# Landmark attention: score tiles of the first four head pairs over three single PSUM banks, pseudo-inverse over two

## The edit

The tiles of half 0 are split by the half e of the partitions of the table (one bank each). The halves go round the banks 6, 7 and 2, and each has an exponential of its own, of 128x512; a tile's scores now wait for all halves but the last of those before. The semaphore counts follow. The pseudo-inverse gives up bank 2: its steps alternate between banks 0 and 1, and the third product of a step waits until the first product has been copied out of the bank that both use. The tiles of half 1 stay as they were.

```diff
--- before.py
+++ after.py
@@ -356,8 +356,9 @@
         HALF_UNITS = 16 + 1
         UNITS = 2 * HALF_UNITS
         HALF_EXPS = NT // 2 + 1
-        EXPS = 2 * HALF_EXPS
+        EXPS = 3 * HALF_EXPS
         PVS = NT // 4 + 1
+        TILE_BANKS = (6, 7, 2)
         PAIR_BANKS = (3, 6)
         LM_BANK = (2, 6)
 
@@ -784,18 +785,32 @@
                 act.wait_ge(S["xt_ps"], b + 1)
                 act.activation(xt, pinv_bank(0), ACT.Copy).then_inc(S["xt_sb"], 1)
 
-            def exp_tiles(b, i, m):
-
-                if i == 0 and m == 0 and not first(b):
+            def exp_halves(b, m):
+
+                if m == 0 and not first(b):
                     act.wait_ge(S["ud_pe"], past(2 * C9 * b))
-                act.wait_ge(S["s3_pe"], EXPS * b + HALF_EXPS * i + m + 1)
-                bank = PAIR_BANKS[m % 2] if i else 6
+                for e in range(2):
+                    act.wait_ge(S["s3_pe"], EXPS * b + 2 * m + e + 1)
+                    bank = ps[:, TILE_BANKS[(2 * m + e) % 3], :]
+                    if m == NT // 2:
+                        act.activation(p3x[:, 0, 256 * e:256 * e + 256], bank[:, 0:256], ACT.Exp).then_inc(S["s3_exp"], 1)
+                        continue
+                    if m % 2 == 0 and m >= 4 and e == 0:
+                        act.wait_ge(S["pv3_pe"], 2 * PVS * b + m // 2 - 1)
+                    a = 2 * m % 8
+                    act.activation(p3[:, a:a + 2, 256 * e:256 * e + 256], bank.rearrange("p (n c) -> p n c", n=2),
+                                   ACT.Exp).then_inc(S["s3_exp"], 1)
+
+            def exp_tiles(b, m):
+
+                act.wait_ge(S["s3_pe"], EXPS * b + 2 * HALF_EXPS + m + 1)
+                bank = PAIR_BANKS[m % 2]
                 if m == NT // 2:
-                    act.activation(p3x[:, i, :].rearrange("p (e c) -> p e c", e=2), ps[:, bank:bank + 2, 0:256],
+                    act.activation(p3x[:, 1, :].rearrange("p (e c) -> p e c", e=2), ps[:, bank:bank + 2, 0:256],
                                    ACT.Exp).then_inc(S["s3_exp"], 1)
                     return
-                if m % 2 == 0 and (i or m >= 4):
-                    act.wait_ge(S["pv3_pe"], 2 * PVS * b + (m // 2 - 1 if i == 0 else 7 + m // 2 if m < 4 else PVS + m // 2 - 1))
+                if m % 2 == 0:
+                    act.wait_ge(S["pv3_pe"], 2 * PVS * b + (7 + m // 2 if m < 4 else PVS + m // 2 - 1))
                 a = 2 * m % 8
                 act.activation(p3[:, a:a + 2, :].rearrange("p n (e c) -> p e n c", e=2),
                                ps[:, bank:bank + 2, :].rearrange("p e (n c) -> p e n c", n=2), ACT.Exp).then_inc(S["s3_exp"], 1)
@@ -811,24 +826,29 @@
 
                 for kind, *what in plan():
                     if kind == "tiles":
-                        exp_tiles(b, *what)
+                        i, m = what
+                        if i == 0:
+                            exp_halves(b, m)
+                        else:
+                            exp_tiles(b, m)
                     elif kind == "next batch" and not last:
                         deviations(b + 1)
                     elif kind == "pinv":
                         s, k = what
+                        here, other = k % 2, 1 - k % 2
                         if s == "init":
                             copy(ym, 0, 1.0)
                             copy(yt, 1, 1.0)
                         elif s == "square":
-                            copy(y2t, 0, 1.0)
+                            copy(y2t, here, 1.0)
                         elif s == "poly":
                             pe[0] += 1
                         elif k < ITERS - 1:
-                            copy(ym, 0, 0.25)
-                            copy(yt, 1, 0.25)
-                            copy(vt, 2, 0.25)
+                            copy(ym, here, 0.25)
+                            copy(yt, other, 0.25)
+                            copy(vt, here, 0.25)
                         else:
-                            copy(vt, 2, 0.25)
+                            copy(vt, here, 0.25)
                 assert done[0] == PI_ACT and pe[0] == PI_PE, (done, pe)
 
             def group(b, k, g, pp, w):
@@ -1132,7 +1152,7 @@
                         elif s == "poly":
                             dve.wait_ge(S["pi_pe"], PI_PE * b + pe[0] + 1)
                             dve.wait_ge(S["pi_dve"], PI_DVE * b + dve_n[0])
-                            dve.tensor_tensor(qm, pinv_bank(1), ylin, ALU.add).then_inc(S["pi_dve"], 1)
+                            dve.tensor_tensor(qm, pinv_bank(1 - k % 2), ylin, ALU.add).then_inc(S["pi_dve"], 1)
                             dve_n[0] += 1
                         pe[0] += {"init": 2, "square": 1, "poly": 1, "next": 3 if k < ITERS - 1 else 1}[s]
                         act_n[0] += {"init": 2, "square": 1, "poly": 0, "next": 3 if k < ITERS - 1 else 1}[s]
@@ -1589,32 +1609,42 @@
 
                 def scores3(n, i, e, bank):
                     r = half_rows(e)
-                    o = ps[:, bank + e, 256 * (n % 2):256 * (n % 2) + 256]
+                    o = ps[:, bank, 256 * (n % 2):256 * (n % 2) + 256]
                     ins = pe.matmul(o, coef_t[r, 128 * n:128 * n + 128], g3[r, 256 * i:256 * i + 256],
                                     start=True, stop=n < NT)
                     if n == NT:
                         ins = pe.matmul(o, qk_xt[:, 2 + i, :], half_of(ql_bd, i, e), start=False, stop=True)
                     return ins
 
-                def tiles(i, m):
+                def halves(m):
+
                     if m == 0:
-                        pe.wait_ge(S["g3_shift"], 2 * b + i + 1)
+                        pe.wait_ge(S["g3_shift"], 2 * b + 1)
+                        pe.wait_ge(S["g_ready"], 2 * b + 2)
                     else:
-                        pe.wait_ge(S["s3_exp"], EXPS * b + HALF_EXPS * i + m - (1 if i else 0))
-                    bank = PAIR_BANKS[m % 2] if i else 6
-                    if m < NT // 2:
-                        for n in (2 * m, 2 * m + 1):
-                            for e in range(2):
-                                ins = scores3(n, i, e, bank)
+                        pe.wait_ge(S["s3_exp"], EXPS * b + 2 * m - 1)
+                    banks = [TILE_BANKS[(2 * m + e) % 3] for e in range(2)]
+                    for n in (2 * m, 2 * m + 1) if m < NT // 2 else (NT,):
+                        for e in range(2):
+                            ins = scores3(n, 0, e, banks[e])
+                            if n == min(2 * m + 1, NT):
+                                ins.then_inc(S["s3_pe"], 1)
+
+                def tiles(m):
+                    if m == 0:
+                        pe.wait_ge(S["g3_shift"], 2 * b + 2)
                     else:
+                        pe.wait_ge(S["s3_exp"], EXPS * b + 2 * HALF_EXPS + m - 1)
+                    bank = PAIR_BANKS[m % 2]
+                    for n in (2 * m, 2 * m + 1) if m < NT // 2 else (NT,):
                         for e in range(2):
-                            ins = scores3(NT, i, e, bank)
+                            ins = scores3(n, 1, e, bank + e)
                     ins.then_inc(S["s3_pe"], 1)
 
                 def weighted(i, g):
                     if i == 1 and g == 0:
                         pe.wait_ge(S["c3_sb"], 2 * b + 1)
-                    pe.wait_ge(S["s3_exp"], EXPS * b + HALF_EXPS * i + 2 * g + 2)
+                    pe.wait_ge(S["s3_exp"], EXPS * b + (2 * HALF_EXPS + 2 * g + 2 if i else 4 * g + 4))
                     for q in range(4):
                         n = 4 * g + q
                         ins = pe.matmul(ps[32 * q:32 * q + 32, 5, :], cf[:, n, :], p3[:, n % 8, :], start=g == 0,
@@ -1622,7 +1652,7 @@
                     ins.then_inc(S["pv3_pe"], 1)
 
                 def weighted_text(i):
-                    pe.wait_ge(S["s3_exp"], EXPS * b + HALF_EXPS * (i + 1))
+                    pe.wait_ge(S["s3_exp"], EXPS * b + (3 if i else 2) * HALF_EXPS)
                     pe.matmul(ps[0:32, 5, :], cf[:, NT, :], p3x[:, i, :], start=False, stop=True,
                               skip_group_check=True).then_inc(S["pv3_pe"], 1)
 
@@ -1645,23 +1675,22 @@
                         dve_n[0] += 1
                     elif s == "square":
                         copied(act_n[0] - (k > 0))
-                        product(0, ym, yt)
+                        product(k % 2, ym, yt)
                         act_n[0] += 1
                     elif s == "poly":
                         copied(act_n[0])
                         pe.wait_ge(S["pi_dve"], PI_DVE * b + dve_n[0])
-                        product(1, y2t, y7)
+                        product(1 - k % 2, y2t, y7)
                         dve_n[0] += 1
                     else:
                         pe.wait_ge(S["pi_dve"], PI_DVE * b + dve_n[0])
-                        if k == 0:
-                            pe.wait_ge(S["g_ready"], 2 * b + 2)
                         if k < ITERS - 1:
```

(13 more changed lines are left out.)

## The computation

```python
def _layernorm(x, axis=-1, eps=1e-05): ...

def _L0_attn_ref(hidden_states, Wqkv, bqkv, Wout, bout):    # HEADS = 16, NUM_LANDMARKS = 64, PINV_ITERS = 6
    def _moore_penrose_pinv(x, num_iters):
        I = jnp.eye(m, dtype=x.dtype)
        V = x
        for _ in range(num_iters):
            KV = x @ V
            V = 0.25 * V @ (13.0 * I - KV @ (15.0 * I - KV @ (7.0 * I - KV)))
        return V
    qkv = hidden_states @ Wqkv + bqkv
    q, k, v = (to_heads(q), to_heads(k), to_heads(v))       # 16 heads of 16
    q = q * scale
    q_l = q.reshape(b, h, m, l, dh).mean(axis=3)            # 64 landmarks, each the mean of 66 tokens
    k_l = k.reshape(b, h, m, l, dh).mean(axis=3)
    attn1 = softmax(q @ k_l^T); attn2 = softmax(q_l @ k_l^T); attn3 = softmax(q_l @ k^T)
    attn2_inv = _moore_penrose_pinv(attn2, PINV_ITERS)
    out = attn1 @ (attn2_inv @ (attn3 @ v))
    out = out.transpose(0, 2, 1, 3).reshape(b, n, d)
    return out @ Wout + bout

h = _L0_tok_ref(x, L0_tok_kernel, L0_tok_bias)               # 4096 tokens of each of 4 batches
h = jnp.concatenate([h, txt], axis=1)                        # and 128 tokens of text
h = h + _L0_attn_ref(_layernorm(h), Wqkv, bqkv, Wout, bout)
h = h + _L0_ffn_ref(_layernorm(h), expert_weights, ...)      # 8 low-rank experts, 2 for each token
```

## Baseline

| what | before |
|---|---|
| median of 3 runs | 1119.5 us (1116.01 to 1120.82) |
| the profiled execution | 1126.27 us, span 1123.4 us, granted clock 0.931 |
| TensorE busy (PE) | 947.6 us, 84% |
| VectorE busy (DVE) | 706.2 us, 63% |
| ScalarE busy (ACT) | 509.9 us, 45% |
| GpSimd busy (POOL) | 247.4 us, 22% |
| exponentials of the tiles, L800, x128 | 126.6 us, 1023 ns each |
| products of the pseudo-inverse, L1633, x3840 | 136.7 us, 228 ns each |

### Its profile

The page is one execution under the profiler, slowest core; times in us unless marked ns, Lnnn a source line. Parts: engine busy times, 40 slices in busy tenths (PEclk is TensorE's granted clock), DMA queues, the critical chain, the costliest instruction groups (busy, mean ns, idle before and its releaser), DMA issues.

```text
span 1123.4 us, 23208 instructions
## 1 busy us (share of the span) xinstructions
PE 947.6 (84%) x10044; PEld 512.1 (46%) x10044; DVE 706.2 (63%) x1115; ACT 509.9 (45%) x831; POOL 247.4 (22%) x349
## 2 busy tenths in 40 slices
PE   3568898999787887998778979989999967887998
PEld 1346442345563422345545323456666645532345
DVE  7878634885685348875966378842323396636984
ACT  1034564564335555552345645533333323563553
POOL 6514000000550000003750004603545220001220
PEclk9588998999888989999789989999999999997999
DMA  8000000001200001013030003334666310001342
GB/s 339 6 1 2 2 1 1 38 39 57 87 2 2 2 1 38 39 57 106 2 95 2 1 1 120 143 121 144 216 206 200 139 42 3 3 1 38 116 138 80
DMA packets 27919, 73.89 MB, mean 66 GB/s; under 512 B 5285, under 2 KB 6569, under 8 KB 27690
## 3 DMA queue, kind: packets, MB, share of 16 engines
q1 hardware_dynamic: 19754, 48.29, 11.8%
q0 software_dynamic: 8064, 24.13, 6.8%
HBM read 36.22 MB, written 36.18 MB: 64 GB/s over the span
## 4 chain that ended last, share of the span: by engine, by line
PE 52%; DVE 20%; issue 5%; ACT 4%; DMA 1%; POOL 0%; SPq 0%; DVEq 0%; ACTq 0%
PE ps L1800 7%; PE ps L1633 7%; DVE arena L1168 5%; DVE m3part L1091 4%; PE ps L1903 4%; PE ps L1919 4%; PE ps L1620 3%; PE ps L1780 3%; PE ps L1784 3%; PE ps L1593 2%; PE ps L1731 2%; ACT prob L800 2%; PE ps L1586 2%; PE ps L1763 2%; DVE r_all L1192 2%
## 5 line engine op out<-in xcount | busy, mean ns | idle before, releaser
L1168 DVE TENSOR_REDUCE arena<-ps 128x16 bf16<-128x1024 f32 x132 | 161.0, 1220 | 88.5 <-PE ps L1731 78.4
L1091 DVE TENSOR_REDUCE m3part<-ps 128x2 f32<-128x1024 f32 x128 | 154.3, 1221 | 59.3 <-PE ps L1586 59.2
L842 ACT ACTIVATE prob<-ps 128x512 f32<-128x512 f32 (+1 forms) x288 | 147.8, 560 | 60.5 <-PE ps L1763 54.7
L800 ACT ACTIVATE prob<-ps 128x1024 f32<-128x1024 f32 x128 | 126.6, 1023 | 74.8 <-PE ps L1593 74.6
L1633 PE MATMUL ps<-arena 64*64 64x64 f32 x3840 | 136.7, 228 | 6.5 <-DVE arena L1135 3.1
L1633 PEld LDWEIGHTS ps<-arena 64*64 64x64 f32 x3840 | 125.9, 142 | 29.5 <-issue 12.7
L809 ACT ACTIVATE arena<-ps 128x512 f32<-128x512 f32 x96 | 56.9, 596 | 90.0 <-PE ps L1633 89.0
L464 POOL TENSOR_TENSOR arena<-xb,sb_const 128x512 f32<-128x512 f32 x7 | 7.7, 1097 | 390.9 <-DMA xb<-x 390.7
L902 ACT ACTIVATE prob<-ps 128x512 f32<-128x512 f32 x96 | 52.0, 595 | 81.2 <-PE ps L1903 81.2
L1586 PE MATMUL ps<-coef_t,g 64*128 64x512 bf16 x256 | 52.1, 425 | 41.0 <-DVE m3part L1091 34.9
L855 ACT ACTIVATE out_sb<-ps 128x512 f32<-128x512 f32 x64 | 38.2, 597 | 95.2 <-PE ps L1800 95.2
(11 more groups left out here) (293 smaller groups left out, 1427.9 us busy)
## 6 DMA issues: line engine op xcount, KB each, us to landing
out<-out_sb SPq DMA_DIRECT2D x32, 512.0 KB, 2.7
rows_dram<-o_even SPq DMA_DIRECT2D x12, 512.0 KB, 8.2
y_dram<-prob SPq DMA_DIRECT2D x12, 512.0 KB, 3.3
arena<-out SPq DMA_DIRECT2D x6, 512.0 KB, 5.3
ql_bd<-rows_dram SPq DMA_DIRECT2D x6, 512.0 KB, 5.4
kl_bd<-rows_dram SPq DMA_DIRECT2D x6, 512.0 KB, 5.5
arena<-out SPq DMA_DIRECT2D x8, 256.0 KB, 2.9
out<-arena SPq DMA_DIRECT2D x8, 256.0 KB, 2.0
```

The source lines that it names most:

```text
L800: act.activation(p3[:, a:a + 2, :].rearrange("p n (e c) -> p e n c", e=2), ps[:, bank:bank + 2, :].rearrange("p e (n c) -> p e n c", n=2), ...
L842: act.activation(p1[:, g, pp, 0:w], ps[:, 2 + pp % 2, 0:w], ACT.Exp).then_inc(S["p1_ready"], 1)
L1091: ins = dve.tensor_reduce(m3part[:, p:p + 2, u % CH], ps[:, bank:bank + 2, :], AX.X, ALU.max)
L1168: dve.tensor_reduce(halves[:, :, MAXROW:MAXROW + 8], ps[:, 0:2, :].rearrange("p a (h c) -> p a h c", c=LM), AX.X, ALU.max).then_inc(S["s1m ...
```

## On the chip

Run time stayed within half a per cent, down by 0.45%.

With the change the kernel took 1113.34 us (median of 9 runs, 1111.47 to 1114.6), and the kernel before, run beside it, 1116.87 us (9 runs, 1113.42 to 1121.11). The ratio is 0.9955, with a 95% interval of 0.9935 to 0.9974: 0.45% faster, which is 5.0 us of 1116.87, between 2.9 and 7.3 us.

What follows compares the result with a forecast made beforehand. The mixed part was taken as TensorE's own work in fixed order, with gaps. Shorter exponential waits, 1.2 to 1.5 us in each of four batches (5 to 6 us), plus 1 us for the clock, gave 1113 us, between 1106 and 1119.

Steps and rivals of the forecast that it cites:

- The chances: Whole kernel: faster by over 0.5% was given 0.51, within 0.5% 0.39, slower 0.10.
- term for the clock: Mixed part: shorter gaps may keep TensorE's clock up, up to 2 us more per batch; 1 us counted in all.
- Start of the mixed part: Second tile's scores start some 0.4 us earlier, the third's about 1.0 us earlier in all, per batch.
- The last tile: One more wait for an exponential, near the end of the mixed part, shortens by some 0.4 us.
- The reduction's waits stand as they are: After the first gaps, TensorE's waits for VectorE's reduction, 4.9 us, stay; what is won is kept but does not grow.
- the 5 to 6 us of the prediction: Gain from shorter waits for exponentials in the mixed parts: 1.2 to 1.5 us in each of four batches.
- The pseudo-inverse on two banks: A step's third product must wait for the first one's copy; it just fits, so nothing was counted.
- The feared stall: Pseudo-inverse: copies stand behind two longer exponentials, third product stalls up to 0.5 us in 20 steps; kernel takes 1127 us.
- ScalarE's 0.17 us per pair of halves: 17 pairs of halves cost ScalarE about 0.17 us more each, against its 15.5 us of idle time.

## Review

### Why the prediction was right, and where it was not

The main cause: scores of a tile no longer wait for the whole exponential of the tile before, but only for all halves except the last, and the third bank is what allows it. The change took 1113.34 us against 1116.87 us for the kernel before beside it, 0.9955 of its time. With the exponentials halved but only two banks and full waits, the kernel took 1121.13 us, 1.0026 of the time before (1118.83 us beside it). With the third bank kept and the full wait put back for the second and third tile of each batch alone it took 1122.83 us, 1.0041 of the time before (1118.29 us beside it), and 1114.39 us, 0.9979, with the full wait put back for all later tiles instead. Whether two banks would do, if the scores of each half waited for its own bank alone, was not tested. (The mixed part, below, is the stretch of some 46 us in each of the four batches in which these tiles run.)

- **The time.** 1113 us, between 1106 and 1119, was forecast from a time before of 1119.5 us; 1113.34 us was measured. The kernel before measured lower beside it, 1116.87 us, so the gain is 3.5 us by the medians and 5.0 us by the ratio of 0.9955, where 6.5 us were forecast. The chances leaned to faster by over 0.5%; it was 0.45%, just on the other side of that line. That the sum came so close is in part luck: its term for the clock was too small for what the profile shows, and the timed gain held less than the profile's, for a reason that was only partly found.
- **Start of the mixed part: about 1.0 us per batch was forecast for the second and third tile.** It held within 0.2 us. In the second batch the time from the first tile's scores to the third's fell from 4.58 us (339.11 to 343.69) to 3.71 us (333.33 to 337.04), 0.87 us. Where no table load stood in the way (the second batch of two kernels, without and with the change, in which the load was moved ahead), waits of 0.96 and 0.76 us became 0.53 and 0.40 us.
- **The last tile: 0.4 us was forecast.** It held within 0.3 us: full waits for all tiles but the first three made the mixed parts 0.6 to 0.7 us longer than with the change (43.02 against 42.43 us in the first batch), and the only wait for an exponential that came back in that batch was the last tile's, 0.59 us. In between, early starts were worth nothing, since VectorE's reduction ended last there.
- **"The reduction's waits stand as they are".** This step was a little off. In the first and fourth batch a fifth wait for the reduction appeared and took back 0.5 us of the 1.6 us won (4.8 to 5.3 us in the first). What the dependency is worth at equal clock is 1.36 us a batch where the table load was moved ahead (43.84 us without the change, 42.48 us with it), and 1.2 and 1.1 us in the second and third batch, where it was not. Four batches give 5.0 to 5.4 us, an estimate from these: the 5 to 6 us of the prediction.
- **The clock: 1 us was counted for the whole kernel.** This term was mis-sized: in the profiled executions the clock gave some 3.6 us (3.7 and 2.6 us won in the first and fourth batch, less 1.36 us each for the waits). They show two kinds of batch. In the first the table load is done before the mixed part, and the fourth has none; there the clock went from 0.93 and 0.96 to 1.00 and TensorE's busy time fell by 2.65 and 1.65 us. In the second and third, the table load of 1.28 us lies in the first gap; the gap was still 1.81 us, the clock stayed at 0.93, and nothing came. The prediction read the second batch alone, where the load is, and took it for all four. The timed executions do not settle whether the clock rose as often in them: their granted clock was 0.943 on average with the change (9 runs), and 0.939 and 0.944 for the kernel before (26 and 19 runs on two chips), while full clock in these two parts would raise it by an estimated 0.004 (0.07 and 0.04 over 42 us each of 1112). The Trainium skill, ScalarE: Activation LUTs, What ACT_TABLE_LOAD costs, gives a load about 1283 ns, and this trace agrees, with 1.28 us each. It adds a drain of about 1380 ns to every switch of the set; of that this trace shows nothing on the path, as the exponential began at 340.88 us, 0.02 us behind the load that ran from 339.58 us, and TensorE's wait was 1.34 us longer than without a load (2.24 against 0.90 us).
- **Why the timed gain is below what the profile shows** is only partly known. The two profiled executions differ by 8.6 us in the mixed parts, the timed ones by 5.0 us. The profiled execution before was a long one, and the clock changes between executions: the same 841 matmuls behind the fourth mixed part took 134.5 us in one and 137.5 us in the other. The halved exponentials on two banks also took 0.26% (0.05 to 0.48%) more than before, which the mixed parts do not show. That this is a cost of the halving elsewhere is possible and not shown.
- **The pseudo-inverse on two banks: nothing was counted.** Right. With this part of the change alone the kernel took 1.0014 of the time before (0.9996 to 1.0033), and a step's three products took 3.02 us after the change, 3.01 us before. In the second batch the copy that the third product waits for ended at 349.94 us, 1.79 us after the first product began, and two of the three products take some 2.0 us (two thirds of 3.02). Over the whole kernel the products waited 2.9 us for ScalarE's copies, before and after. The feared stall of 0.5 us in each of 20 steps did not come; it adds up to 10 us, which on top of the 1113 us forecast makes 1123 us and not the 1127 us that the prediction gave for it.
- **ScalarE's 0.17 us per pair of halves** was an overestimate for the path. The busy time rose as said (two of 595 ns against 1023 ns), but the two overlap and take 1.08 us end to end, 0.06 us more than the 1.02 us of one whole.

### What to carry to other kernels

When a consumer and a producer hand one buffer back and forth in tiles, look first at where the wait for it really ends last: here only at the second and third tile and at the last of 17, since elsewhere another engine's reduction did. A third bank with half tiles was enough here to let the producer run during the last half. Before shortening such a gap, see what else is in it: a ScalarE table load of 1.28 us lay in it in two of four batches. With one tiny exponential that moves the load ahead of the stage, these two mixed parts went from 46.1 and 46.0 us to 42.5 and 43.8 us and their granted clock from 0.93 to 1.00 and 0.96; the kernel took 0.9923 of the time before in place of 0.9955, with intervals that just overlap. Without the change the same edit brought nothing that could be measured (1.0009). The Trainium skill, ScalarE: Activation LUTs, Table sets: the hidden batching unit, has that the exponential and the square root belong to different sets; the trace agrees, with one load of 1.28 us before the square roots and one before the next exponential.

### What the runs showed of the hardware that was not expected

- TensorE's granted clock fell after gaps of about one microsecond at the start of the mixed part. In the first batch before, gaps of 1.07 and 0.90 us came before scores that took 0.61 us where they take 0.39 us at full clock, and the next product took 1.97 us against 1.15 us. With gaps of 1.06, 0.47 and 0.46 us after the change the same product took 1.15 us. A single gap does not decide it: later in that same part TensorE waited 1.1 to 1.3 us for the reduction four times, and the matmuls right behind each of these gaps still took 0.39 us. The rows before and then after the change:

```profile
109.44 0.61 PE L1593 MATMUL ps<-g,coef_t 64*128 64x256 bf16 x4 [0.90 <-ACT prob L800]
...
111.71 1.97 PE L1633 MATMUL ps<-arena 64*64 64x64 f32 x32
```

```profile
107.34 0.39 PE L1613 MATMUL ps<-g,coef_t 64*128 64x256 bf16 x4 [0.47 <-ACT prob L801]
...
108.74 1.15 PE L1663 MATMUL ps<-arena 64*64 64x64 f32 x32
```

- It is not a sharp rule. Over the eight kernels profiled, of the 20 mixed parts with 1.8 us or more of waits for exponentials and the old waits at the start, one had a clock of 1.00; of the 8 with the early start and no table load in the gap, six had 1.00 and two 0.96; of the 4 with the early start and a table load in it, none. The fourth batch, with the same instructions in both, had 1.00 and 42.49 us in the profile after the change and 0.96 and 43.63 us in that of the kernel with the early table load. With more of it at the low clock a mixed part took up to 2.3 us more (46.18 against 43.84 us with equal waits).
- The same table load was hidden in one batch and not in the next. In the first batch it ran from 106.62 us, before the scores were there; in the second it began at 339.58 us, after them, and TensorE waited 2.24 us instead of 0.90 us. In the program ScalarE has one more semaphore wait before the first exponential in all batches but the first; that this is what holds the load back was not tested.
